# The norm ahead of the second attention: pairs of tiles on VectorE, or tile by tile on VectorE and GpSimd in turn

## The edit

The pair loop is replaced by a loop over single tiles. VectorE still gathers, adds back and takes the statistics of all four tiles. For tiles 0 and 2 it also refines and applies the norm (`norm_tile`); for tiles 1 and 3 it stops at the first guess of the reciprocal root (`norm_stats`), and GpSimd refines it and applies the norm (`norm2_pool`). `ln_done[2]` is counted up in the order of the tiles: VectorE waits for tile 1's before it starts the statistics of tile 2, and GpSimd waits for the tile before its own before it applies. GpSimd's split of the next weights comes behind this. `last_back` of tile 1 moves from bank 4 to bank 5.

```diff
@@ -630,7 +630,7 @@
                 else:
                     st.step(ins)
 
-        LAST_BANK = (3, 4, 1, 2)
+        LAST_BANK = (3, 5, 1, 2)
 
         def last_back_dve(dve, st, layer, t):
 
@@ -1137,28 +1137,22 @@
                                  scale=-0.5).then_inc(qks_ready, 1)
 
         def norm2_dve(dve, st):
-
-            for first in range(0, NT, 2):
-                pair = slice(first, first + 2)
-                for t in range(first, first + 2):
-                    gathered_dve(dve, st, 0, t)
-                    last_back_dve(dve, st, 0, t)
-                    st.step(nc.vector.bn_stats(stats[:, t, :], h[:, t, :]))
-                    st.step(nc.vector.bn_aggr(mv[:, t, :], stats[:, t, :]))
-                v, y, w, q = var[:, pair], rstd[:, pair], newton[:, 0, :], newton[:, 1, :]
-                st.step(nc.vector.tensor_scalar(v, mv[:, pair, 1], LN_EPS, None, ALU.add))
-                st.step(nc.vector.tensor_scalar(y.bitcast(I32), v.bitcast(I32), -0.5, float(RSQRT_MAGIC), ALU.mult, ALU.add))
-                st.step(nc.vector.tensor_tensor(w, y, y, ALU.mult))
-                st.step(nc.vector.tensor_tensor(w, w, v, ALU.mult))
-                st.step(nc.vector.tensor_scalar(q, w, -0.5, 1.5, ALU.mult, ALU.add))
-                st.step(nc.vector.tensor_tensor(y, y, q, ALU.mult))
-                st.step(nc.vector.tensor_tensor(w, y, y, ALU.mult))
-                st.step(nc.vector.tensor_tensor(w, w, v, ALU.mult))
-                st.step(nc.vector.tensor_scalar(q, w, 0.375, -1.25, ALU.mult, ALU.add))
-                st.step(nc.vector.tensor_tensor(q, q, w, ALU.mult))
-                st.step(nc.vector.scalar_tensor_tensor(y, q, 1.875, y, ALU.add, ALU.mult))
-                for t in range(first, first + 2):
-                    norm_apply(nc.vector, t, h, xn, ln_done[2])
+            for t in range(NT):
+                gathered_dve(dve, st, 0, t)
+                last_back_dve(dve, st, 0, t)
+                if t % 2:
+                    norm_stats(dve, st, t, h, outer_guess)
+                else:
+                    if t:
+                        dve.wait_ge(ln_done[2], t)
+                    norm_tile(dve, st, t, h, xn, ln_done[2])
+
+        def norm2_pool(pool, own, guesses):
+            for n, t in enumerate(range(1, NT, 2)):
+                pool.wait_ge(outer_guess, guesses + n + 1)
+                refine(nc.gpsimd, newton[:, 1, :], own.step, t, own.step)
+                pool.wait_ge(ln_done[2], t)
+                norm_apply(nc.gpsimd, t, h, xn, ln_done[2])
 
         def values1_dve(dve, st):
             dve.wait_ge(v_ready, NT)
@@ -1429,13 +1423,14 @@
             moe_pool(pool, 0)
             for t in range(NT):
                 gather(pool, 0, t)
+            norm2_pool(pool, own, 1)
             pool.wait_ge(ln_done[2], NT)
             for s in range(2):
                 low_first(pool, 1, s, 16)
                 low_second(pool, 1, s, 16)
 
             def outer(t):
-                pool.wait_ge(outer_guess, t + 2)
+                pool.wait_ge(outer_guess, t + 4)
                 refine(nc.gpsimd, newton[:, 1, :], own.step, t, own.step)
                 norm_apply(nc.gpsimd, t, h, xn, ln_done[3])
 
```

## The computation

```python
h = patches(x) @ tok_weight.T * scale
h = h + causal_softclamp_attention(layernorm(h))     # first attention
h = h + top2_moe_silu(layernorm(h))                  # 8 experts
h = h + random_feature_attention(layernorm(h))       # second attention
h = h + top2_moe_gelu(layernorm(h))                  # 8 experts
```

## Baseline

| what | value |
|---|---|
| time, median of 3 runs | 421.34 us (420.37 to 423.51) |
| profiled execution: its time, its span | 422.03 us, 420.3 us |
| TensorE busy | 373.8 us, 89% of the span |
| VectorE busy | 233.7 us, 56% |
| ScalarE busy | 173.8 us, 41% |
| GpSimd busy | 199.8 us, 48% |
| chain that ended last, by engine | PE 72%, DVE 11%, issue 5%, ACT 5%, DMA 3%, POOL 2% |

### One profiled run, no edit

One profiled execution on the slowest core, in us unless ns is written; L12 is line 12 of the kernel. 1 busy time (PEld: TensorE's weight loads), 2 busy tenths in 40 slices (PEclk: granted clock), 3 DMA queues, 4 the chain that ended last, 5 costly groups with the idle time before them and its releaser, 6 DMA issues.

```text
span 420.3 us, 9618 instructions
## 1 busy us (share of the span) xinstructions
PE 373.8 (89%) x3452; PEld 320.9 (76%) x3452; DVE 233.7 (56%) x799; ACT 173.8 (41%) x409; POOL 199.8 (48%) x132
## 2 busy tenths in 40 slices
PE   4999999998879999999949998999986788989866
PEld 4888888887669999899934876788865677878752
DVE  1842244544456555555517507677978586756745
ACT  1155353443034454545420358777711534344420
POOL 0013802013064798989670490013567237886642
PEclk9999999999869999999985898999976599999995
DMA  8999600000014788778037200000000177876423
GB/s 272 415 419 436 276 2 27 0 27 1 2 55 170 298 305 310 281 309 331 16 89 299 117 2 2 1 2 2 26 1 27 66 242 242 285 260 232 133 67 100
DMA packets 15728, 64.51 MB, mean 154 GB/s; under 512 B 2768, under 2 KB 7888, under 8 KB 10960
## 3 DMA queue, kind: packets, MB, share of 16 engines
q1 hardware_dynamic: 14160, 59.88, 38.3%
q0 software_dynamic: 1536, 4.20, 3.1%
HBM read 54.70 MB, written 9.37 MB: 152 GB/s over the span
## 4 chain that ended last, share of the span: by engine, by line
PE 72%; DVE 11%; issue 5%; ACT 5%; DMA 3%; POOL 2%; another core or an unknown queue 1%; DVEq 0%; ACTq 0%; SPq 0%
PE ps L808 9%; PE ps L810 8%; PE ps L809 8%; PE ps L475 7%; PE ps L531 4%; PE ps L482 4%; PE ps L508 3%; PE ps L1477 3%; PE ps L1263 3%; PE ps L1275 3%; PE ps L1111 2%; PE ps L713 2%; PE ps L714 2%; PE ps L494 2%; PE ps L1251 2%
## 5 line engine op out<-in xcount | busy, mean ns | idle before, releaser
L808 PE MATMUL ps<-xeT,wslot 128*128 128x160 bf16 x384 | 83.9, 239 | 10.9 <-DVE hid L891 7.9
L809 PE MATMUL ps<-xeT,wslot 128*128 128x160 bf16 x384 | 83.6, 238 | 0.0
L1007 POOL TENSOR_TENSOR area_q<-wslot 128x4096 bf16<-128x4096 f32 x8 | 56.1, 7015 | 27.8 <-DMA wslot<-blob_dram 27.8
L1013 POOL TENSOR_TENSOR area_w<-wslot 128x2048 bf16<-128x2048 f32 x16 | 57.6, 3602 | 8.2 <-DMA wslot<-blob_dram 8.0
L810 PE MATMUL ps<-xeT,area_q 128*128 128x160 bf16 x256 | 54.5, 236 | 0.0
L808 PE MATMUL ps<-hid,wslot 128*128 128x160 bf16 x256 | 53.7, 233 | 0.0
L809 PE MATMUL ps<-hid,wslot 128*128 128x160 bf16 x256 | 53.6, 233 | 0.0
L810 PE MATMUL ps<-hid,area_w 128*128 128x160 bf16 x256 | 53.5, 233 | 0.0
L808 PEld LDWEIGHTS ps<-xeT,wslot 128*128 128x128 bf16 x384 | 38.6, 100 | 15.9 <-DVE hid L891 10.9
L1007 POOL TENSOR_TENSOR area_w<-wslot 128x2048 bf16<-128x2048 f32 x8 | 28.8, 3602 | 33.0 <-DVE xn L253 16.7
L897 DVE TENSOR_TENSOR ps<-act_g,ps 128x160 f32<-128x160 f32 x64 | 20.7, 327 | 39.8 <-ACT act_g L854 39.8
(11 more groups left out here) (195 smaller groups left out, 839.7 us busy)
## 6 DMA issues: line engine op xcount, KB each, us to landing
wslot<-blob_dram SPq DMA_DIRECT2D x8, 2048.0 KB, 7.6
wslot<-blob_dram SPq DMA_DIRECT2D x16, 1024.0 KB, 5.7
wslot<-blob_dram SPq DMA_DIRECT2D x8, 1031.0 KB, 4.9
slots_dram<-hid SPq DMA_DIRECT2D x8, 544.0 KB, 12.2
xe<-slots_dram SPq DMA_DIRECT2D x14, 128.0 KB, 2.2
slots_dram<-ye SPq DMA_DIRECT2D x14, 128.0 KB, 2.4
area_x<-x_dram SPq DMA_DIRECT2D x4, 384.0 KB, 6.6
area_w<-wq_dram SPq DMA_DIRECT2D x1, 1024.0 KB, 9.5
```

The source lines that it names most:

```text
L808: nc.tensor.matmul(out, w_high[:, s, high_at:high_at + P], x_high, start=first, stop=False)
L809: nc.tensor.matmul(out, w_high[:, s, high_at:high_at + P], x_low, start=False, stop=False)
L1007: nc.gpsimd.tensor_tensor(w_low1[L][:, s, :], wslot[:, s, 0:SECOND[L]], w_high[:, s, 0:SECOND[L]], ALU.subtract).then_inc(main[L].low1_rea ...
L1013: nc.gpsimd.tensor_tensor(w_low2[:, s, :], wslot[:, s, o:o + KF * D], w_high[:, s, o:o + KF * D], ALU.subtract).then_inc(main[L].low2_read ...
```

## Expected

TensorE was taken to bound the kernel where the change acts. A faster tile 0, the later tiles' slack and the slipped split summed to zero, with perhaps 0.2 us lost: 421.5 us, between 419.6 and 423.5.

## On the chip

New time over old: 1.0159, so slower.

| | kernel before | changed kernel |
|---|---|---|
| time, median of ten runs | 422.76 us (420.37 to 431.12) | 430.33 us (426.55 to 435.45) |
| ratio to the kernel before | | 1.0159 (95%: 1.0114 to 1.0205) |
| span of the profiled execution | 420.3 us | 426.6 us |

The change makes the kernel 1.6% slower, and the interval excludes no change. Some executions of a kernel fall into a slower state (here one of the ten before and two of the ten after); the ratios leave these out, and so differ a little from the quotients of the medians. The page of the changed kernel: its span, and the shares of the chain that ended last by engine.

The account below looks back on a forecast made before the run.

Parts of the forecast that it names:

- TensorE sets the pace at the norm: At the last expert's back-multiplications and the transposes after them, TensorE works without a wait, so tile 0 was not awaited.
- the norm's slack: Normed tiles are ready before TensorE's transposes: tile 1 some 2 us ahead, tile 3 0.6 us, at worst a few tenths lost.
- A faster tile 0: Without pairing, tile 0's norm is ready near 227.2 us, but gains nothing, since TensorE cannot come to it before 230.2.
- that work is wanted only by the next mixture of experts: GpSimd's weight split slips behind tile 3's norm by some 6 us, taken as free because its result is wanted late.
- the sum: The forecast's total for the whole change: zero, with perhaps 0.2 us lost.
- the rival chosen for a slower end: GpSimd's norm takes twice as long, TensorE idles about 7 us, about 428.5 us; chance of over 1% slower 0.06.

## Afterwards

### Why the prediction was wrong

**The main cause.** No change was predicted (421.5 us, between 419.6 and 423.5), and 430.33 us were measured, 1.016 of the kernel before. The change makes GpSimd finish the norm later, and with it GpSimd's split of the next layer's weights, four pieces of 3.6 us that wait for the norm of all tiles. The split started at 244.21 us instead of 237.31, and its last two pieces fell on VectorE's scaling of the second attention's values, whose steps read and write SBUF alone. The step that scales the factors waited for GpSimd's running piece (1.17 us instead of 0.22), and the first multiplication of the values by them for the next piece (3.72 instead of 0.43). That put VectorE's next work for TensorE back by 4.25 us. TensorE sat idle for 4.98 us and then ran its next matmuls at a granted clock of 0.50, the lower level, where they took 4.23 us (262.02 to 266.25) instead of 3.09 at 0.72 (257.27 to 260.36), 1.14 us more. Together the 4.25 and the 1.14 us are 5.4 of the 5.52 us that were lost from TensorE's first back-multiplication to the second attention's first output projection. With the split held back until the values were scaled, and all else as in the changed kernel, the time was 422.92 us, 0.998 of the kernel before (0.994 to 1.002).

**Right: TensorE sets the pace at the norm, and the norm's slack holds.** The prediction had tile 0 ready 3.2 us after its statistics began, tile 1 near 233.7 and tile 3 near 243.4, ahead of TensorE's transposes. Less the 0.50 us by which the profiled execution ran later, they were ready at 227.2, 233.9 and 243.6 us (tile 3's application on GpSimd began at 242.88 and took 1.25), and TensorE's transposes stood at 236.00 and 244.07, without idle time. A faster tile 0 gained nothing, as expected. GpSimd needed 4.08 us for tile 1 (230.32 to 234.40) and 3.83 us for tile 3 (240.30 to 244.13) where 3.84 was forecast.

**Wrong: "that work is wanted only by the next mixture of experts".** The prediction saw that GpSimd's weight split slips, and its size (about 6 us) was right: it started 6.4 us later after the 0.50 us are taken off. But its price was read from who waits for its result, and so the sum put it at nothing, where it cost some 5.5 us in the trace. The prediction did not ask what the split would run beside at its new place. The kernel before left 1.75 us between the split's end (251.58) and the scaling of the values (253.33), and a slip of 6.4 us overran that. With nothing but the split put later in the kernel before, the time was 433.24 us, 1.024 of it (1.018 to 1.030), so the slip alone is enough. The cost is not settled to the microsecond there: the trace shows 7.14 us more between the first back-multiplication and the first output projection, the medians differ by 9.7.

**Wrong: the rival chosen for a slower end.** The prediction's way to a slower end was GpSimd taking twice as long for the norm beside VectorE. It did not: a tile took GpSimd 4.08 and 3.83 us, and it was VectorE that waited, for some 4 us, and only at the values, some ten microseconds after the norm. That the measured time lies near the 428.5 us which this rival gave is chance; none of the late tiles that it was worked out from occurred.

**Why the kernel before does not show the wait.** In the mixtures of experts GpSimd splits weights too, and VectorE's products beside it (128x160) last 0.30 to 0.33 us, as long as without a split. Those steps read the accumulator; in the kernel before, none of VectorE's steps that start during a piece of a split has all its operands in SBUF. The values' steps have: when one of their factors was read from the accumulator, with the split beside them as in the changed kernel, each multiplication took 0.42 us again and the time was 424.01 us, 1.001 of the kernel before (0.998 to 1.005). In the changed kernel's own trace a VectorE step with one operand in the accumulator began at 252.63, in the middle of GpSimd's piece, and two of them took 1.28 us, as before.

The Trainium skill, page SBUF — State Buffer, section Who interferes with whom, says that VectorE and GpSimd share one pair of SBUF ports, that a VectorE instruction with two SBUF inputs contends with a GpSimd instruction that reads SBUF, and that for a two-port mode "Whoever issues first gets the shared pair for the whole instruction; the other fully blocks". The traces agree: GpSimd's piece had started first both times, both waits, in steps of 1.17 and 3.72 us, ended within 0.3 us of the end of a GpSimd piece, and both were gone with an operand in the accumulator. The multiplication has two inputs in SBUF; the scaling of the factors has one, and whether it ran in a two-port mode no run here shows.

**Not explained.** From the first output projection to the first matmul of the second mixture of experts, the changed kernel took 52.44 us against 51.12 (284.63 to 337.07, and 278.61 to 329.73 in the kernel before). The two run level for the first 42 us of it; in the next 4 us the granted clock was 0.50 in the changed kernel and 0.91 in the kernel before, and the same four matmuls took 0.99 us instead of 0.58. The kernel with the factor in the accumulator took 52.44 us there too, at 0.50, and the one with the split held back 51.32 us, at 0.88; both had the time of the kernel before over their runs, so these 1.3 us are not put down to the change. Why the clock was low there in some of the traces is not shown.

### What to carry to other kernels

When a change makes GpSimd start a long piece later, list what VectorE does at the new place, and which of those steps take their operands from SBUF alone; such a step can wait for nearly a whole GpSimd piece, here 3.3 us for 0.4 us of work. That GpSimd's result is wanted late says nothing on this. Two cures were measured here, and both give the time back: hold the split until VectorE's steps are done (ratio 0.998), or let those steps read one operand from the accumulator (1.001).

### What the runs showed of the hardware

- A VectorE scaling with one operand, SBUF to SBUF, waited for GpSimd as well (1.17 us and, in the kernel before with a later split, 2.46 us, against 0.22), not only the multiplication with two. From and to the accumulator it took 0.29 us beside the same GpSimd piece.
- GpSimd's long pieces were not held up in return: those of this split took 3.60 us in every kernel, with and without VectorE waiting behind them.
- The idle time cost more than the delay itself: after 4.98 us without matmuls the granted clock was 0.50 for the next 4.3 us, against 0.72 for the same matmuls in the kernel before, and they took 1.14 us longer.
